# A graph network's convolutions: which landed gather Pool waits for ahead of a round

**Trace summary.** One profiled execution on the slowest core, in us unless ns is written; L12 is line 12 of the kernel. 1 busy time (PEld: TensorE's weight loads), 2 busy tenths in 40 slices (PEclk: granted clock), 3 DMA queues, 4 the chain that ended last, 5 costly groups with the idle time before them and its releaser, 6 DMA issues. The chain is left out here.

```text
span 6030.5 us, 75495 instructions
## 1 busy us (share of the span) xinstructions
PE 3346.5 (55%) x13479; PEld 2417.9 (40%) x13480; DVE 2750.8 (46%) x6682; ACT 2082.8 (35%) x5020; POOL 3748.8 (62%) x3707
## 2 busy tenths in 40 slices
PE   4355555555646666665834753056666664229990
PEld 1144444344434444443723752034444443216660
DVE  6655555532234444443544353555555557402223
ACT  4433333332333333332311310055555554313331
POOL 4266666666766666665777777777777773530006
PEclk7577777777967777777977987578888885569995
DMA  2233333333133333334211211011111115241114
GB/s 73 91 96 93 94 94 94 92 96 70 39 84 101 99 100 100 101 99 84 36 18 10 46 31 14 4 27 27 27 27 27 27 27 116 83 161 55 56 55 131
DMA packets 280618, 407.59 MB, mean 68 GB/s; under 512 B 93991, under 2 KB 197765, under 8 KB 280262
## 3 DMA queue, kind: packets, MB, share of 16 engines
q0 software_dynamic: 142720, 275.10, 19.7%
q1 hardware_dynamic: 137798, 131.50, 7.1%
HBM read 323.82 MB, written 81.61 MB: 67 GB/s over the span
## 5 line engine op out<-in xcount | busy, mean ns | idle before, releaser
L1156 PE MATMUL conv_ps<-conv_msg,conv_S 128*128 128x256 f32 x3328 | 1202.6, 536 | 991.6 <-DMA conv_msg<-relu_xn_table,GI 521.4
L1156 PEld LDWEIGHTS conv_ps<-conv_msg,conv_S 128*128 128x128 f32 x3328 | 907.0, 281 | 1314.5 <-issue 1121.2
L1128 DVE TENSOR_TENSOR ACC<-ACC,conv_ps 128x256 f32 x1664 | 700.9, 421 | 1190.0 <-PE conv_ps L1156 1082.6
L683 POOL DMA_INDIRECT edges_by_src<-packed,rank_i x800 | 953.9, 1192 | 308.9 <-issue 240.9
L1079 POOL DMA_INDIRECT conv_msg<-relu_xn_table,GI x832 | 800.4, 962 | 430.3 <-issue 235.3
L1079 POOL DMA_INDIRECT conv_msg<-conv_table,GI x832 | 788.2, 947 | 380.0 <-issue 233.9
L1852 POOL DMA_INDIRECT gat_msg<-attn_table,GI x832 | 824.9, 992 | 266.6 <-issue 253.3
L1099 ACT ACTIVATE conv_S<-iota_row,LOC 128x128 f32<-128x128 f32 x1664 | 507.9, 388 | 890.9 <-PE conv_ps L1156 806.2
L1905 PE MATMUL gat_ps<-gat_M,gat_S 128*128 128x260 f32 x1664 | 600.1, 509 | 373.9 <-DVE ACC L1959 223.4
L1905 PEld LDWEIGHTS gat_ps<-gat_M,gat_S 128*128 128x128 f32 x1664 | 378.6, 247 | 519.5 <-issue 463.1
L2508 POOL DMA_INDIRECT combine_y<-expert_out,combine_at x98 | 94.2, 961 | 578.5 <-ACTq L2496 557.2
(11 more groups left out here) (428 smaller groups left out, 5116.8 us busy)
## 6 DMA issues: line engine op xcount, KB each, us to landing
expert_in<-heads_zrow SPq DMA_DIRECT2D x53, 256.0 KB
experts_xe<-expert_in SPq DMA_DIRECT2D x106, 128.0 KB
expert_out<-experts_y SPq DMA_DIRECT2D x106, 128.0 KB, 1.7
conv_msg<-relu_xn_table,GI POOLq DMA_INDIRECT x832, 2.7
conv_msg<-conv_table,GI POOLq DMA_INDIRECT x832, 2.7
gat_msg<-attn_table,GI POOLq DMA_INDIRECT x832
edges_by_src<-packed,rank_i POOLq DMA_INDIRECT x800, 3.1
relu_xn_table<-begin_rx SPq DMA_DIRECT2D x49, 128.0 KB, 1.7
```

What stands on the lines that cost most here:

```text
L683: pool.indirect_dma_start(edges, bass.IndirectOffsetOnAxis(ap=m.rank_i[:, j:j + 1], axis=0), m.packed[:, j:j + 1], None).then_inc(sent[g % ...
L1128: nc.vector.tensor_tensor(acc, acc, ps[k % NB][:, 0:D], ALU.add).then_inc(added, 1)
L1156: nc.tensor.matmul(ps[k % NB][:, 0:D], S[:, h % 2, k, :], msg[:, h * RING + k, :], start=True, stop=True).then_inc(summed, 1)
```

**Old kernel.**

| | us |
|---|---|
| median of three runs | 6035.27 |
| lowest and highest run | 6032.69, 6035.34 |
| the profiled execution: its own time | 6032.18 |
| the profiled execution: its span | 6030.5 |
| Pool busy | 3748.8 (62%) |
| TensorE busy | 3346.5 (55%) |
| VectorE busy | 2750.8 (46%) |
| ScalarE busy | 2082.8 (35%) |
| Pool's gathers of the first convolution, x832 | 800.4 |
| Pool's gathers of the second convolution, x832 | 788.2 |
| gathers of the first convolution start | 297.2 to 1465.3 |
| gathers of the second convolution start | 1686.2 to 2849.6 |

**Computes.**

```python
def gine_conv(x, edge_index, w1, b1, w2, b2):
    src, dst = (edge_index[0], edge_index[1])
    msg = jax.nn.relu(x[src])
    agg = jax.ops.segment_sum(msg, dst, num_segments=x.shape[0])
    h = x + agg
    h = jax.nn.relu(h @ w1 + b1)
    return h @ w2 + b2
...
out = jax.nn.relu(gine_conv(x, edge_index, w11, b11, w12, b12))
out = gine_conv(out, edge_index, w21, b21, w22, b22)
```

**Change tried.** Six gathers of a round, in place of seven, count on the first semaphore, and two, in place of one, on the second. Pool waits on the first alone, TensorE on both; the counts that they wait for follow. Both convolutions use this code.

```diff
         def landed(r, h):
 
-            return (r - h) * (16 * (RING - 1) // DEEP) + 16 * (RING - 1)
+            return (r - h) * (16 * (RING - 2) // DEEP) + 16 * (RING - 2)
 
         def last_landed(r, h):
 
-            return (r - h) * (16 // DEEP) + 16
+            return (r - h) * (32 // DEEP) + 32
...
                 if r >= 1:
-                    pool.wait_ge(got[(r - 1) % DEEP], ((r - 1) // DEEP + 1) * 16 * (RING - 1))
+                    pool.wait_ge(got[(r - 1) % DEEP], ((r - 1) // DEEP + 1) * 16 * (RING - 2))
                 for k in range(RING):
                     t = r * RING + k
                     pool.indirect_dma_start(msg[:, h * RING + k, :], None, table,
-                                            bass.IndirectOffsetOnAxis(ap=m.GI[:, t:t + 1], axis=0)).then_inc(got[h] if k < RING - 1 else got_last[h], 16)
+                                            bass.IndirectOffsetOnAxis(ap=m.GI[:, t:t + 1], axis=0)).then_inc(got[h] if k < RING - 2 else got_last[h], 16)
```

**Effect.** The kernel now needs 3.4% less time.

| | before | after |
|---|---|---|
| median of three runs, us | 6035.27 | 5832.07 |
| lowest and highest run, us | 6032.69, 6035.34 | 5830.52, 5832.27 |
| span of the profiled execution, us | 6030.5 | 5830.6 |
| Pool busy, us | 3748.8 | 3751.5 |
| first convolution: first to last gather, us | 1168.2 | 1067.5 |

The ratio is 0.9664, with a 95% interval of 0.9647 to 0.9682: 203 us less, and a span of 199.9 us less. The last two rows are differences of starts (1465.3 - 297.2 and 2849.6 - 1686.2 before, 1364.6 - 297.1 and 2644.9 - 1585.9 after). They fall by 100.7 and 104.4 us, 205.1 together, so the whole gain lies in the two streams of gathers; the other stages keep their lengths within a few us.

What follows compares the result with a forecast made beforehand. Pool's stream of gathers was taken to bind both convolutions. Waits of 275.6 us less 62 us of usual gaps gave 214 us saved, with 10 to 15 us expected back: 5834 us, between 5810 and 5900.

Steps and rivals of the forecast that it cites:

- Pool binds, TensorE and VectorE have slack: Both convolutions: Pool's gathers bind; in the second, TensorE is busy 63%, about 7.0 us of an 11.2 us round, VectorE 46%.
- The whole extra idle time goes, with 0.27 us to spare: Pool after a round's eighth gather: 0.99 us extra idle vanishes; next gather could start near 2005.93, Pool ready at 2006.20.
- 214 us, of which 10 to 15 come back: Pool's waits over 205 rounds: 275.6 us less 62 of usual gaps saves 214; late landings or engines return 10 to 15.
- the deduction as forecast: Both convolutions: 10 to 15 us of the saving expected back, in late landings and rounds where another engine is late.
- Transfers keep up with an unbroken stream: Convolution gathers: plausibly sustained without the pause, as attention gathers start every 1.30 us with smaller rows; transfer engines busy 35%.
- The strongest way to slower: Convolution gathers: transfers pile up without the pause; 0.1 us more on each of 1664 eats 166 us; slower had chance 0.04.

**Why the prediction was right.**

The prediction was 5834 us, between 5810 and 5900; measured were 5832.07 us.

**The main cause.** In both convolutions Pool's stream of indirect gathers sets the time, one every 1.25 us. Ahead of each round of eight, Pool waited for the seventh gather of the round just issued and started the next 2.23 us after the eighth's start; with the wait at the sixth it starts it after 1.25 us. That is 0.98 us less in each of 206 places, 202 us, and 203 us were measured. With the gathers regrouped on the semaphores in the same way but Pool again waiting for seven, the kernel took 6042.03 us beside 6038.3 us for the one before.

**Pool binds, TensorE and VectorE have slack: right.** The prediction gave TensorE about 7.0 us of work in a round that would take 10.1. Afterwards TensorE is busy 64% of the time in the second convolution and still idles 374.0 us there until gathers land. An addition on Pool that nothing uses, put ahead of each round of the changed kernel, moved the next round's first gather by 0.54 us, or 111 us in all, and the kernel grew by 119 us: no other engine hid it.

**The whole extra idle time goes, with 0.27 us to spare: right.** It was read from one distance: the sixth was issued 1.25 us before the seventh, so it should land before Pool is ready. Pool's waits for landed gathers fell from 275.6 us in 205 places to 14.8 us in 6. With Pool's wait on landed gathers taken out of the changed kernel it took 5819.13 us, so the wait for six had at most 13 us left to give. With Pool waiting for all eight the kernel took 6303.22 us, 265 us more than before the change. The cost thus follows the place of the gather that is waited for, up to where Pool is ready anyway. The 0.27 us itself was not measured.

**214 us, of which 10 to 15 come back: right in the main.** The 6 waits that are left hold 14.8 us, or 13 beyond the usual gap of 0.30 us each, which is the deduction as forecast, nearly all of it for late landings in the last two rounds of each convolution; no wait of Pool for another engine appeared. The streams of gathers became 205.1 us shorter, 9 less than 214, because 3 to 4 us came from a place that the prediction did not name: pauses of Pool in every eleventh round became a little shorter. The other stages took 2 us of it back by the median times, 5 us by the spans. That the forecast met the time within 2 us is partly luck, as these small terms cancel.

**Transfers keep up with an unbroken stream: right, and not from the closest evidence.** The prediction leaned on the attention gathers, which start every 1.30 us throughout but whose rows are smaller (272 bytes against 1,024). The trace after shows it for the large rows: 110 GB/s in place of 100, the transfer engines busy 38% in place of 35%, and a median landing of 2.7 us over both convolutions, as before. Only in the last rounds of each convolution did landings grow late, 4.9 us in the middle from 1325 to 1345 us. The strongest way to slower, 0.14 us more on each gather, did not come: the median stayed at 946 ns. A landing of 2.7 us beside a start every 1.25 us means that about two gathers are under way at a time. The Trainium skill, page "DMA: Bandwidth & Descriptors", section "Anatomy of one DMA — SWDGE (gpsimd) path", says of such a transfer that its fixed part of about 2.0 us is dominated by completion latency and that data movement adds bytes over 436 GB/s. For 131,072 bytes that is an estimate of 2.3 us; the trace has 2.7 us. The trace also shows that following gathers overlap this delay, as one starts every 1.25 us.

**What to carry to other kernels.**

Where one engine issues transfers back to back and waits now and then for one of its own to land, the wait costs what is left of the time until that one lets the engine go on, once the engine has issued what stands behind it. Take this time from the timeline, from the start of the transfer waited for to the first start behind the wait: 3.48 us for the seventh gather in the kernel before (2003.70 to 2007.18), of which two distances of 1.25 us are used up, so 0.98 us is the cost; for the eighth, where Pool waited for all eight, 3.53 us and one distance, so 2.28 us; for the sixth three distances, 3.75 us, so nothing. The profile's 2.7 us from issue to landing is too short for this sum: it would give 0.2 us for the seventh. Moving the wait to one transfer earlier gains at most one distance and stops gaining where the engine is ready anyway, so look at how far the new target is from that point. Ask of such a wait what it protects. Here reuse of the buffer is guarded by another wait, and taking this one out gave 5819 us, with a median landing of 2.7 us as before.

**What was not expected of the hardware.**

The transfers were not equally quick throughout. Four of the six waits that are left stand in the last two rounds of either convolution, among them these in the timeline of Pool after the change:

```profile
1342.07 0.94 POOL L1079 DMA_INDIRECT conv_msg<-relu_xn_table,GI  x1 [3.68 <-DMA conv_msg<-relu_xn_table,GI]
...
2622.24 0.95 POOL L1079 DMA_INDIRECT conv_msg<-conv_table,GI  x1 [4.51 <-DMA conv_msg<-conv_table,GI]
```

The DMA view of the kernel after, of 1300 to 1320 us and then of 1325 to 1345 us (share of the 16 transfer engines; issues with the median us to landing):

```profile
DMA packets 769, 2.11 MB, mean 105 GB/s; under 512 B 256, under 2 KB 256, under 8 KB 768
...
q0 software_dynamic: 768, 2.10, 36.4%
...
conv_msg<-relu_xn_table,GI POOLq DMA_INDIRECT x17, 2.7
...
DMA packets 606, 1.67 MB, mean 84 GB/s; under 512 B 198, under 2 KB 198, under 8 KB 606
...
q0 software_dynamic: 606, 1.67, 71.5%
...
conv_msg<-relu_xn_table,GI POOLq DMA_INDIRECT x13, 4.9
```

The same instructions move less, 84 GB/s against 105, while the transfer engines are busy for twice the share, and a landing takes 4.9 us in place of 2.7. The kernel before shows the same at its end of the stage (63.3% at 70 GB/s, 6.4 us, from 1435 to 1455 us). In these rounds the transfers, not Pool's issue, set the pace: with Pool's wait on landed gathers taken out, Pool issued its last gather of the first convolution at 1353.6 us in place of 1364.6, but TensorE began that stage's last round only at 1367.15 in place of 1371.53, so 11.0 us gave 4.4. The kernel's code says what these gathers fetch. 832 slots are the room for the worst case; a tile's last slot is part empty, so 100,000 / 128 + 49 / 2, or about 806 slots, are needed (an estimate for edges spread evenly over the 49 tiles). A slot that no tile needs takes its list from the padding behind the edges, where every entry names row 0 of the table. The landings grow late at the gathers that start from about 1326 us on, which is the 807th. The attention gathers, whose lists are built in the same way, show it too, in the kernel before: the transfer engines are busy 16.6% at 26 GB/s from 4900 to 4920 us and 87.7% at 21 GB/s from 4975 to 4995 us. So the late gathers are most likely those that fetch one row 128 times. No run gave these slots other rows, so the cause is not shown.

Pool also pauses in every eleventh round, ahead of the second gather and waiting for nothing that the profile shows. After the change there are 18 such pauses, 26 us in all, 21 beyond the usual gap; the kernel before has 18 as well, about 30 us in all. One of them, after the change:

```profile
2063.27 0.94 POOL L1079 DMA_INDIRECT conv_msg<-conv_table,GI  x1 [1.47 <-issue]
```

Without Pool's wait on landed gathers there is none, and the idle time put down to issue is 19.2 us less. So part of what that kernel gained (5819.13 us against 5832.07) lies here and not in the waits. What the pause is stays open.

TensorE's granted clock was higher where its pauses were shorter: 0.83 from 2000 to 2400 us after the change, against 0.78 in the same stretch before, both means between its two levels of 1.2 and 2.4 GHz. The matrix products of the convolutions fell from 536 to 516 ns each. That this gave anything here is not shown, as TensorE waited for gathers in either kernel.
